# Scores of two attentions as pairs of 64-row matmuls, with operands padded to four variants instead of eight

### Which function is being tuned?

```python
# causal linear attention (q, k after a linear map; phi(x) = elu(x) + 1 + 1e-4)
q = phi(q) / sqrt(16); k = phi(k)
num = einsum('blhe,blhef->blhf', q, cumsum(einsum('blhe,blhf->blhef', k, v), axis=1))
den = einsum('blhe,blhe->blh', q, cumsum(k, axis=1)) + 1e-4
x = x + layernorm((num / den) @ Wout.T + bout) * gamma + beta
# softmax attention to ctx, keys and values both ctx, no projections
w = softmax(einsum('bthc,bshc->bhts', q * s, k * s))      # s = 1 / sqrt(sqrt(16))
x = x + einsum('bhts,bshc->bthc', w, v)
```

### What does the change do?

`qm` and `km` get four variants instead of eight: variant a holds head a of the lower 64 partitions and head a + 4 of the upper 64. A unit's scores contract only the 64 partitions of its four heads, against the same 64 rows of the other operand. The scores of units i and i + 1, which use the two halves, are issued one after the other at even steps. Their waits are those of the single matmuls; the bank rings stay at 4 and 2. The builders of `qm` make 8 tiles of 128x256 on VectorE and 8 on ScalarE, instead of 16 and 16; the zeroing of `km` covers half as much.

```diff
-    qm = sb("qm", [P, KD, NT, CT])
+    qm = sb("qm", [P, KD, NV, CT])        # NV = NT // 2, the same for km
-    def four(g):
-        return slice(4 * (g % 2), 4 * (g % 2) + 4)
+    def rows_of(g):
+        return slice(HP * (g % 2), HP * (g % 2) + HP)
...
-            sp.dma_start(km[r, :, a, :], dram["ctx_t"][r].rearrange("p c b t -> p c (b t)")).then_inc(km_loaded, 16)
+            sp.dma_start(km[r, :, a % NV, :], dram["ctx_t"][r].rearrange("p c b t -> p c (b t)")).then_inc(km_loaded, 16)
...
-            for g in (2 * c, 2 * c + 1):
-                for a in range(4 * (g % 2), 4 * (g % 2) + 4):
-                    last = dve.tensor_scalar(qm[:, c, a, pair(0)], rr[:, c, pair(0)], FEAT_EPS, of_head[:, a:a + 1],
-                                             ALU.add, ALU.mult)
-                last.then_inc(qm_done[0], 1)
+            for a in range(NV):
+                last = dve.tensor_scalar(qm[:, c, a, pair(0)], rr[:, c, pair(0)], FEAT_EPS, of_head[:, a:a + 1],
+                                         ALU.add, ALU.mult)
+            last.then_inc(qm_done[0], 1)
...
         def scores(u):
             b, g = u // NG, u % NG
             pe.wait_ge(kt_done, g // 2 + 1)
-            pe.wait_ge(qm_done[b // 2], g + 1)
+            pe.wait_ge(qm_done[b // 2], g // 2 + 1)
             if u - 3 > 0:
                 pe.wait_ge(wt_done, u - 3)
             pe.wait_ge(er_done, 2 * min(u + 1, 4))
-            pe.matmul(units[u % 4], kt[:, g // 2, batch(b)], qm[:, g // 2, four(g), batch(b)],
+            r = rows_of(g)
+            pe.matmul(units[u % 4], kt[r, g // 2, batch(b)], qm[r, g // 2, :, batch(b)],
                       start=True, stop=True).then_inc(sc_done, 1)
...
             pe.wait_ge(wt_done, NU - 4 + min(u + 1, 2))
             if u - 1 > 0:
                 pe.wait_ge(sub_done, u - 1)
-            pe.matmul(units[u % 2], qt[:, b, g // 2, :], km[:, g // 2, four(g), batch(b)],
+            r = rows_of(g)
+            pe.matmul(units[u % 2], qt[r, b, g // 2, :], km[r, g // 2, :, batch(b)],
                       start=True, stop=True).then_inc(sc_done, 1)
...
         for i in range(2 * NU + VALUES_LAG):
-            if i < NU:
+            if i % 2 == 0 and i < NU:
                 scores(i)
-            elif i < 2 * NU:
+                scores(i + 1)
+            elif i % 2 == 0 and i < 2 * NU:
                 scores_second(i - NU)
+                scores_second(i - NU + 1)
```

More of the change, by code:

```diff
@@ L195, in attentions_0 @@
     NT = P // H0E
+    NV = NT // 2
+    HP = P // 2
     NU = NG * NB
@@ L212, in attentions_0 @@
     bv_bc, bo_bc, gamma_bc, beta_bc = (sb(n, [P, D]) for n in ("bv_bc", "bo_bc", "gamma_bc", "beta_bc"))
-    of_head = sb("of_head", [P, NT])
-    eps_of_head = sb("eps_of_head", [P, NT])
+    of_head = sb("of_head", [P, NV])
+    eps_of_head = sb("eps_of_head", [P, NV])
     mask = sb("mask", [P, P])
@@ L230, in attentions_0 @@
     y = sb("y", [P, NB, D])
-    km = sb("km", [P, KD, NT, CT])
+    km = sb("km", [P, KD, NV, CT])
     v2 = sb("v2", [P, NB, H0, H0E + 1])
@@ L362, in scalar @@
         act.wait_ge(head_step, 3)
-        for g in range(NG):
-            act.wait_ge(f_done, 2 * (g // 2) + 1)
-            for a in range(4 * (g % 2), 4 * (g % 2) + 4):
-                last = act.activation(qm[:, g // 2, a, pair(1)], rr[:, g // 2, pair(1)], ACT.Identity,
+        for c in range(KD):
+            act.wait_ge(f_done, 2 * c + 1)
+            for a in range(NV):
+                last = act.activation(qm[:, c, a, pair(1)], rr[:, c, pair(1)], ACT.Identity,
                                       scale=of_head[:, a:a + 1], bias=eps_of_head[:, a:a + 1])
@@ L412, in vector @@
         dve.wait_ge(ident_done, 1)
-        dve.tensor_reduce(of_head[:], k.ident[:].rearrange("p (a c) -> p a c", c=H0E), AX.X, ALU.add).then_inc(head_step, 1)
+        dve.tensor_reduce(of_head[:], k.ident[:].rearrange("p (s a c) -> p a s c", a=NV, c=H0E), AX.XY, ALU.add).then_inc(head_step, 1)
         dve.wait_ge(head_step, 1)
```

### What does the profiler show before the change?

The page is one execution under the profiler, slowest core; times in us unless marked ns, Lnnn a source line. Parts: engine busy times, 40 slices in busy tenths (PEclk is TensorE's granted clock), DMA queues, the critical chain, the costliest instruction groups (busy, mean ns, idle before and its releaser), DMA issues.

```text
span 494.2 us, 6276 instructions; the slowest of 8 cores (482.3 to 494.2 us)
## 1 busy us (share of the span) xinstructions
PE 438.2 (89%) x2220; PEld 346.9 (70%) x2220; DVE 337.4 (68%) x641; ACT 223.8 (45%) x352; POOL 102.4 (21%) x111
## 2 busy tenths in 40 slices
PE   1599999996888999999999997799989799999673
PEld 0366777784776777877877786577889577999432
DVE  6784489862878646664765545758796977857694
ACT  2291015543583634643554440366254563555363
POOL 5600021210232413422432341601020500000000
PEclk9995699995999999999999999799999989999989
DMA  7910000002242225225330102500010600000001
GB/s 157 284 31 1 0 1 1 2 1 86 102 154 67 104 86 166 90 91 165 118 112 26 42 2 76 190 2 0 1 45 1 255 0 2 2 0 1 0 0 44
DMA packets 11170, 31.01 MB, mean 63 GB/s; under 512 B 2426, under 2 KB 3844, under 8 KB 10756
## 3 DMA queue, kind: packets, MB, share of 16 engines
q1 hardware_dynamic: 11140, 30.62, 20.1%
HBM read 30.09 MB, written 0.52 MB: 62 GB/s over the span
## 4 chain that ended last, share of the span: by engine, by line
PE 53%; DVE 15%; issue 4%; ACT 3%; POOL 0%; POOLq 0%; DVEq 0%; ACTq 0%
PE c_p L109 7%; PE c_p L110 6%; PE c_p L111 6%; PE c_po L111 3%; PE c_po L109 3%; PE c_po L110 3%; PE e_sc L1805 2%; PE d_pj L109 2%; PE d_pj L110 2%; PE d_pj L111 2%; PE e_pj L109 2%; PE e_pj L111 2%; PE e_pj L110 2%; PE e_po L1834 2%; DVE d_xn L166 1%
## 5 line engine op out<-in xcount | busy, mean ns | idle before, releaser
L863 POOL TENSOR_TENSOR c_g_lo<-c_g,c_g_hi 128x512 fp32r<-128x512 f32 x40 | 52.4, 1310 | 129.1 <-ACT c_g_hi L877 129.1
L885 ACT ACTIVATE c_s<-c_p,ca_b 128x512 f32<-128x512 f32 x40 | 27.5, 688 | 68.5 <-PE c_p L111 68.5
L957 DVE TENSOR_TENSOR c_s<-c_s,c_pw 128x512 f32<-128x512 f32 x32 | 21.8, 682 | 38.1 <-ACT c_s L885 37.2
L109 PE MATMUL c_p<-ca_x_hi,c_w_hi 128*128 128x512 f32 x80 | 31.9, 399 | 2.9 <-DVE c_g L961 2.9
L961 DVE SCALAR_TENSOR_TENSOR c_g<-c_p,ca_b,c_s 128x512 f32<-128x512 f32 x40 | 30.0, 751 | 4.0
L109 PE MATMUL c_p<-ca_x_hi,ca_w_hi 128*128 128x512 f32 x80 | 32.5, 407 | 0.0
L110 PE MATMUL c_p<-ca_x_lo,ca_w_hi 128*128 128x512 f32 x80 | 32.1, 401 | 0.0
L111 PE MATMUL c_p<-ca_x_hi,ca_w_lo 128*128 128x512 f32 x80 | 31.9, 399 | 0.0
L877 ACT ACTIVATE c_g_hi<-c_g 128x512 fp32r<-128x512 f32 x40 | 25.0, 625 | 15.1 <-DVE c_g L961 15.1
L111 PE MATMUL c_p<-ca_x_hi,c_w_lo 128*128 128x512 f32 x80 | 31.2, 390 | 0.0
L110 PE MATMUL c_p<-ca_x_lo,c_w_hi 128*128 128x512 f32 x80 | 31.2, 389 | 0.0
(11 more groups left out here) (387 smaller groups left out, 1150.5 us busy)
## 6 DMA issues: line engine op xcount, KB each, us to landing
ca_raw<-in_moe_w SPq DMA_DIRECT2D x30, 512.0 KB, 4.2
ca_raw<-in_attn_w SPq DMA_DIRECT2D x8, 512.0 KB, 4.8
es_wall<-in_L_xattn_Wkv SPq DMA_DIRECT2D x1, 1024.0 KB, 7.3
fw_w_raw<-in_L_ffn_w_gate SPq DMA_DIRECT2D x1, 1024.0 KB, 4.8
fw_w_raw<-in_L_ffn_w_up SPq DMA_DIRECT2D x1, 1024.0 KB, 7.0
fr_w_raw<-in_L_ffn_w_down SPq DMA_DIRECT2D x1, 1024.0 KB, 9.0
res<-in_x SPq DMA_DIRECT2D x2, 256.0 KB, 3.8
ab_w_raw<-in_L_attn_Wqkv SPq DMA_DIRECT2D x1, 512.0 KB, 6.2
```

Source lines behind the costliest of these rows:

```text
L109: e.matmul(out, w_hi, x_hi, start=first, stop=False)
L863: pool.tensor_tensor(g_lo[e % 2][:, h, :], g[h % 2][:], g_hi[e % 2][:, h, :].bitcast(F32), ALU.subtract).then_inc(glo_done, 1)
L885: act.activation(s1[h % 2][:], p1[h % 2][:], ACT.Silu, bias=b12[:, e, h:h + 1]).then_inc(silu_done, 1)
L957: dve.tensor_tensor(s1[h % 2][:], s1[h % 2][:], weight, ALU.mult).then_inc(sw_done, 1)
```

### What were the times without the change?

| what | value |
|---|---|
| median time, 2 runs | 495.42 us |
| profiled execution: time / longest span (core 3) | 496.13 us / 494.2 us |
| spans of the other seven cores | 482.3 to 486.4 us |
| mean granted TensorE clock, core 3 / core 0 | 0.952 / 0.966 |
| TensorE matmul busy, core 3 | 438.2 us (89%) |
| VectorE busy | 337.4 us (68%) |
| ScalarE busy | 223.8 us (45%) |
| GpSimd busy | 102.4 us (21%) |

### Faster or slower?

Run time went up by 4.9%.

The changed kernel takes 518.12 us (median of 11 runs) where the kernel before takes 495.87 us (10 runs). The ratio is 1.0487 with a 95% interval of 1.0407 to 1.0567: slower by 4.9%. In part of the runs of every kernel the cores of one die or both ran at a lower granted clock than usual; medians are over all runs of a kernel, ratios over the other runs alone.

A forecast was written before the change was run, and what follows sets the result against it. TensorE was taken to bound the first attention and the second's later half. Gains of 2.2 and some 3 us cancelled a 4 to 5 us loss; half clock on the slowest core added 2 us: 497 us, range 485 to 511.

The forecast's parts named there:

- A half-clock stretch comes at least as often and lasts a little longer: plus 2 us.: Slowest core: pairs thin out matmul work and leave TensorE idle in the second attention, so half-clock stretches add 2 us.
- An undisturbed core stays near 485 us.: Cores without a half-clock stretch: gains and the 4 to 5 us loss cancel, leaving the time near 485 us.
- The strongest way to a slower end is half clock in the second attention, 508 us.: Second attention at 1.2 GHz to its end: some 22 us more, about 508 us; slower by over 2% had chance 0.3.
- The two halves of a pair overlap only at their seam, 0.4 us per pair.: First attention's 8 pairs: in-order issue limits overlap to 0.4 us of 1.86 us per pair, gaining some 3 us.
- Pairs that need both banks expose about 0.6 us each in the second attention, 4 to 5 us.: Second attention: pairs wait for both subtractions, then VectorE for scores; eight pairs at 0.6 us lose 4 to 5 us.
- Half the VectorE tiles of qm go, 2.2 us earlier to the first mask.: Path to the first mask: 8 VectorE tiles of qm at 0.27 us each go, gaining 2.2 us.

### Why was the prediction wrong?

**The main cause.** With the score matmuls of 64 rows TensorE's granted clock falls from 2.4 to 1.2 GHz between about 31 and 37 us, on every core, and stays there for most of the two attentions, and all TensorE work there then takes nearly twice as long. With the one line that restricts the scores to 64 rows taken out, and all else of the change kept, the kernel took 499.4 us, 1.0016 times the time before (0.9964 to 1.0068), against 1.0487 for the change; nine of its ten runs took 495.2 to 504.7 us, and none of the changed kernel less than 513.9. With the 64-row scores kept but issued one at a time, as before the change, TensorE was busy 20.00 of 20 us, with as many score columns in the kernel as before, and the clock stood at 0.50: 550.6 us. What it is about 64-row matmuls that loses the clock stays open: that half the array's rows rest, or that TensorE changes between 64-row scores and 128-row value products.

**The sum.** On core 0 the mean clock over the 98 us from the first score to the last value products was 0.64, so about 35 us of full-clock time were lost (98 x 0.36); before the change it was 2 us (0.95 over 43 us). Against these 33 us stand 3.1 us of earlier start and 16 pairs at 0.55 us, 8.8 us, and about 2 us for the shorter building of qm: 19 us. TensorE's two waits for a bank of scores in the second attention add 1.8 us: 21 us, where core 0 ended the two attentions 22.4 us later than before. The last 1 to 2 us are not divided further; the means of such windows are no finer than that.

**The forecast was 497 us, in a range of 485 to 511; it was 518.** Step by step:

- *"A half-clock stretch comes at least as often and lasts a little longer: plus 2 us."* This step failed. The direction was right and the size was not: instead of one core in eight for 20 us, all eight cores spent most of some 100 us at half clock, which on core 0 cost about 33 us. It was argued from TensorE's idle time and thinner work; that 64-row matmuls might not hold the clock as 128-row ones do was not thought of at all. TensorE did not have to wait for the clock to fall: it was busy 20.00 of 20 us in the kernel of single 64-row scores.
- *"An undisturbed core stays near 485 us."* There was none: the shortest span of the profiled run was 506.8 us.
- *"The strongest way to a slower end is half clock in the second attention, 508 us."* The mechanism named was the one that came, but it was confined to the second attention and given the smaller chance. The first attention lost the clock too (0.64 over 37 us, +7.7 us net). With the change in the first attention alone the kernel took 503.8 us, 1.0175 times before (1.0099 to 1.0251).
- *"The two halves of a pair overlap only at their seam, 0.4 us per pair."* Mis-sized. They overlap whole: a pair takes 1.06 us instead of 1.86 at full clock. But the whole step of a pair and two units of value products went from 3.50 us (34.71 to 38.21) only to 2.95 us (29.65 to 32.60): 0.55 us gained, since the 16 value products behind a pair take 1.89 us where two groups of 8 took 1.62. Most of that 0.27 us comes with the 64-row form: behind a pair of 128-row scores 16 value products took 1.70 us, and with 64-row scores issued one at a time the step of one score and 8 value products took 2.05 us at full clock instead of 1.75. The Trainium skill's page "TensorEngine Tiling (Array Packing)", section "Key Properties", says that changing the tiling mode drains TensorE; that fits these 0.30 us for a change to 64 rows and back, though that TensorE drains is not itself to be seen in a trace.
- *"Pairs that need both banks expose about 0.6 us each in the second attention, 4 to 5 us."* Near in size as a cost of each core, but not seen in the time. With the scores issued in pairs and nothing else changed, the second attention of core 0 took 44.5 us; before it took 43.3 us, of which 2.1 us came from half clock at its end, so the pairs cost 3.3 us. TensorE waited 2.1 us of them for the subtractions. That kernel still took 492.8 us, 0.9945 times before (0.9908 to 0.9982), because none of its cores had the 20 us at half clock that made one core the slowest before. In the changed kernel these waits of TensorE came to 1.8 us on core 0.
- *"Half the VectorE tiles of qm go, 2.2 us earlier to the first mask."* Right: on core 0 the first mask came 5.1 us earlier (27.86 instead of 32.99 us), 2.0 us of it from the tiles. The other 3.1 us were missing from the sum. They are the earlier first score: zeroing `km` on GpSimd took 3.65 instead of 7.06 us, and two normalization steps of VectorE beside it took 5.60 instead of 9.01 us. In all kernels with four variants of `km` the first score began at 24.7 to 27.1 us, in all with eight at 28.3 to 30.5 us. The Trainium skill's page "SBUF — State Buffer", section "SBUF: two separate sides", says that GpSimd and VectorE share a port pair that one of them locks for its whole instruction; the trace agrees: the step beside the zeroing took 7.09 us, one such step alone 0.41 us.

**On the rule for the clock.** With 64-row scores issued one at a time TensorE was busy 20.00 of 20 us, stretch after stretch, and the clock stood at 0.50; before, on the same core in the same stretches, it was busy 19.93 and 20.00 of 20 us with 128-row scores, and the clock stood at 1.00. The Trainium skill's page "TensorE: Matmul & The Clock Gate", section "What's actually happening", says that the gate follows how busy TensorE has recently been. By the busy time of the profile alone the 64-row kernel would have kept the clock; here the measurement decides. Fewer working rows do not explain everything either: with each pair of 64-row scores issued twice, both halves of the array worked together for 1.9 us per pair, as long as two 128-row scores take, and the clock was still lost in the second attention on every core (0.56 from 90 to 120 us on core 4). Nor do 128-row scores hold it always: one core of eight lost it for 20 us before the change. No run separates the rows from the change between the two forms; that would take a kernel that changes form with as many rows at work.

### What carries over to other kernels?

Before packing or narrowing matmuls in a stage with many tiny ones (17 columns here), look at what holds the clock there: if padded, full-row matmuls are the only dense work, they may be what keeps 2.4 GHz for everything else, as here, zeros and all. A core that already shows a half-clock stretch in the old profile with TensorE always busy is a hint that the stage is near the edge. Look also at the cores that do not set the time: a cost on each of them (3.3 us here) can hide behind one slow core. Halving a GpSimd memset at the start may be worth more than the VectorE work that one had in mind (3.1 us against 2.0 here).

### What was not expected of the hardware?

- Two 64-row fp32 matmuls of 512 columns on opposite halves of the array ran fully side by side: 1.06 us a pair, against 1.05 us for a single 64-row one and 0.94 us for a single 128-row one.
- The same TensorE busy share (20.00 and 19.93 of 20 us) and the same columns of a score, with 64 rows instead of 128, went with a granted clock of 0.50 instead of 1.00.
- A 64-row score between 128-row value products cost 0.30 us more than a 128-row one, 0.19 us of it in the unchanged value products behind it (1.00 instead of 0.81 us for 8).
- A granted clock of 0.81, between the two levels, stood on all cores from 28 us at the latest to 30 us in the two kernels with `km` of four variants and 128-row first scores, on one die for up to 14 us, and on two cores of the changed kernel. What brings it is open. The Trainium skill's page "TensorE: Matmul & The Clock Gate", section "Seeing it yourself", tells of a peak-current limit at 13/16 of the clock once three cores of a die run dense matmuls; the figure agrees.
- With the change in the first attention alone, the clock came back within some 10 us of the first 128-row score of the second attention (67 us) and then held. In the changed kernel it came back once on core 0 as well, with 64-row scores, but only for some 12 us.
